# Loading an expert tile's bias row and token metadata from ScalarE's queue instead of SyncE's

## The chip, the cores and the metric

The kernel runs on one core of a Trainium2 chip. The metric is the device time of one execution in microseconds. The profile shows one execution of the program: TensorE (PE, its weight loads as PEld), VectorE (DVE), ScalarE (ACT), GpSimd (POOL) and SyncE (SP), which computes nothing and issues transfers. A name with a q (SPq, ACTq) is an engine's sequencer: there the engine issues a DMA, reads a register or waits.

## What is computed

A graph-convolution block and then a mixture-of-experts block over 2048 tokens of width 256, with 8 experts of hidden width 768 and the best 2 experts for each token:

```
x = x + gnn(layernorm(x), adj, W1, b1, W2, b2)       # two layers, adj is 2048 x 2048
logits = xn @ Wg; top 2 of 8 experts, C = softmax over the 2
h = xn @ W1[e];  g = xn @ W3[e] + b3[e]
out = sum over e of C[e] * ((silu(h) * g) @ W2[e])
x = x + out
```

The change touches only the last three lines.

## The kernel before

Everything up to about 306 us of the profiled execution is the graph part, the gate and the routing: each token's normalized row, its weight and its number are scattered into a DRAM tensor `routed`, one region for each expert, and padding rows close each region. The weights of all experts stay in SBUF, each split into a high and a low fp16 part. What follows is the **expert stage**: 39 tiles of 128 routed rows (`TILES`), of which any may belong to any expert. A small SBUF `table` tells each tile's start row, the place of its weights and its expert, and engines read it into registers while they run.

For tile t, with s = t mod 3 the buffer (`UN` = 3):

- SP transposes the 128 token rows from `routed` into `xt_in[s]` (`load_tile`, L425), three tiles ahead.
- PE computes `hidden(t)`, 18 matmuls with 512 columns into PSUM banks 0 to 2 (L745), and then `down(t-2)`, 18 matmuls with 256 columns (L760). Its sequencer reads the weights' place from the table before each (L766). The loop over tiles goes back every three tiles (L295).
- ACT applies silu in two pieces (`silu`, L945; 512 and 256 columns), when PE has finished banks 0 and 1, and then bank 2.
- DVE adds the bias row `b3_in[s]` to the other half (`gate_g`, L1196, two pieces) and multiplies the halves (`activate`, L1207).
- ACT casts the product to the high part (`act_high`, L793), DVE weighs the rows of tile t-2 by `meta[s]` (`y_weigh`, L1217), and then makes the low part (`act_low`, L1212), which counts `fa_lo` up.
- SP waits for `fa_lo` and transposes both parts within SBUF (`move_act`, L439); `down(t)` waits for it.
- POOL adds the weighed rows to `total` in DRAM with an indirect DMA (L545). It begins each when the one before has landed (`fy_added`).

Two small loads belong to this: the expert's bias row of 768 values, broadcast to 128 partitions (`load_b3`, L434), used three tiles later, and the weight and token number of each row (`load_meta`, L429), used by `y_weigh(t)` two tiles later and then as index by POOL. Each needs a register read of the table first (L433, L416). `load_meta(t)` may overwrite its buffer only when the add of tile t-3 has landed, so a wait for `fy_added` stands ahead of it. Before the change all four transfers are issued by SP, in one order that is written out by hand in SP's `tile` (L442): activations of t, tokens of t+3, bias of t+3, metadata of t. A last copy of `total` to the output (L458) waits for all adds.

Of the kernel before, what the change touches and what calls it, by code (L numbers as in the profile page):

```python
# [23 lines left out]
P = 128  # L24
# [13 lines left out]
TOP = 2  # L38
# [14 lines left out]
def moe_gnn_kernel(nc, x, adj, gnn_w1, gnn_b1, gnn_w2, gnn_b2, wg, w1, w2, w3, b3, out):  # L53
    N, D = x.shape
    E, _, F = w1.shape
    NT, KD, KF = N // P, D // P, F // P
# [7 lines left out]
    ROW = D + 2  # L64
    REG = N + P
    TILES = TOP * N // P + E - 1
    UN = 3
# [14 lines left out]
    routed = nc.dram_tensor("routed_rows", (E * REG, ROW), F32, kind="Internal").ap()  # L82
# [5 lines left out]
    with ExitStack() as ctx:  # L88
# [3 lines left out]
        def sem(name):  # L92
            return ctx.enter_context(nc.semaphore(name))
# [23 lines left out]
        meta = fixed[:, 56:56 + 2 * UN].rearrange("p (s a) -> p s a", s=UN)  # L117
# [39 lines left out]
        def split_before(m):  # L157

            return m + 1 - (SLOTS if m < FEW_SLOTS + SLOTS else SLOTS_LATE)
# [8 lines left out]
        for c in range(NC + 1):  # L168
            free_to = E * EW if c == NC else EXT + c * ADJC
            m = 0  # L170
            while m < E * PIECES:
                e, n = m // PIECES, m % PIECES
# [22 lines left out]
        for name, n in (("st_2", 24), ("mv_2", 8), ("logits", 32), ("best", 32), ("best_ix", 32),  # L195
# [37 lines left out]
        table = gw_2[0:1, 2 * UN * ROW:2 * UN * ROW + 6 * TILES].bitcast(I32).rearrange(  # L233
            "p (a t) -> p a t", a=3)

        free = 2 * KD * N
        b3_in = tu[:, free:free + 2 * UN * F].bitcast(F32).rearrange("p (s f) -> p s f", s=UN)
# [27 lines left out]
        b3_arrived = [sem(f"b3_arrived{s}") for s in range(UN)]  # L265
# [15 lines left out]
        scattered, carried = sem("scattered"), sem("carried")  # L281
        piece_hi, piece_lo = sem("piece_hi"), sem("piece_lo")
        count_mm, pads_known, table_ready = sem("count_mm"), sem("pads_known"), sem("table_ready")
        pad_built, pad_stored = sem("pad_built"), sem("pad_stored")
        meta_arrived = [sem(f"meta_arrived{s}") for s in range(UN)]
# [3 lines left out]
        fy_mm, fy_ready, fy_added, out_stored = sem("fy_mm"), sem("fy_ready"), sem("fy_added"), sem("out_stored")  # L289

        def ffn_tiles(eng, tile):

            for t in range(UN):
                tile(t, t, 0)
            with eng.Fori(1, TILES // UN) as i:  # L295
                for s in range(UN):
                    tile(i * UN + s, s, i)
# [17 lines left out]
        def load_piece(eng, e, n, m):  # L315

            dst = arriving(m)
            if n < 2 * KD:
                w, k = (w1, w3)[n // KD], n % KD
                src = w[bass.ds(e, 1), k * P:(k + 1) * P, :].rearrange("a p f -> (a p) f")  # L320
            else:
                h = n - 2 * KD
                src = w2[bass.ds(e, 1), h * NP * P:(h + 1) * NP * P, :].rearrange(
                    "a (f p) d -> (a p) f d", p=P)
                dst = dst.rearrange("p (f d) -> p f d", f=NP)
            eng.dma_start(dst, src).then_inc(piece_arrived[slot_of(m)[0]], 16)

        def load_last(eng, n):

            eng.wait_ge(piece_lo, split_before((E - 1) * PIECES + n))  # L330
            load_piece(eng, E - 1, n, (E - 1) * PIECES + n)

        def store_pad(eng, e):

            end = eng.value_load(pad_row[:, e:e + 1], min_val=e * REG, max_val=e * REG + N)
            eng.dma_start(routed[bass.ds(end, P), :], pad[:, :]).then_inc(pad_stored, 16)

        AHEAD = NT // 2 - 4

        def block_of(g, first):  # L340
# [25 lines left out]
        @block.sync  # L366
        def _(sp):
            for c in range(NC):
                sp.dma_start(x_all[:, TPC * c:TPC * (c + 1), :], x_t[:, TPC * c:TPC * (c + 1), :]
                             ).then_inc(x_arrived[c], 16)  # L370
            for r in range(TPC):
                sp.dma_start(adj_rows[r], adj[r * P:(r + 1) * P, :]).then_inc(row_arrived[r], 16)
            for r in range(TPC):

                sp.wait_ge(adj_tp, GPC - TPC + (r + 1))
                sp.dma_start(adj_rows[r], adj[(TPC + r) * P:(TPC + r + 1) * P, :]).then_inc(row_arrived[r], 16)
            with sp.Fori(2, NC) as c:
                for r in range(TPC):

                    sp.wait_ge(adj_tp, (c - 1) * GPC + (r + 1) * GPR)  # L380
                    sp.dma_start(adj_rows[r], adj[bass.ds((c * TPC + r) * P, P), :]
                                 ).then_inc(row_arrived[r], 16)

            sp.wait_ge(h_parts, KD * NC)
            for n in range(PIECES):
                if n == 2 * SLOTS - 1:
                    sp.wait_ge(o_ready, KD)
                if n >= SLOTS:  # L390
                    sp.wait_ge(piece_lo, n + 1 - SLOTS)
                load_piece(sp, 0, n, n)
            with sp.Fori(1, FEW_SLOTS // PIECES) as e:
                for n in range(PIECES):
                    sp.wait_ge(piece_lo, e * PIECES + (n + 1 - SLOTS))
                    load_piece(sp, e, n, PIECES + n)

            sp.wait_ge(o_ready, KD * (NC - 1))
            for m in range(FEW_SLOTS, (E - 1) * PIECES):
                sp.wait_ge(piece_lo, split_before(m))  # L400
                load_piece(sp, m // PIECES, m % PIECES, m)

            for n in range(LAST_BY_SP):
                load_last(sp, n)

            sp.wait_ge(pad_built, 1)
            sp.dma_start(total[N:N + P, :], pad[:, 0:D]).then_inc(pad_stored, 16)
            sp.wait_ge(pads_known, 1)  # L410
            for e in range(E):
                store_pad(sp, e)
            sp.wait_ge(table_ready, 1)

            def start_of(t):
                return sp.value_load(table[:, 0, bass.ds(t, 1)], min_val=0, max_val=E * REG - P)  # L416


            first_starts = [start_of(t) for t in range(UN)]
            sp.wait_ge(pad_stored, 16 * (E + 1))  # L420
            sp.wait_ge(scattered, 16 * NT * TOP)
            sp.wait_ge(y_stored, 16 * NC)

            def load_tile(s, start):
                sp.dma_start_transpose(xt_in[:, s].rearrange("p h k w -> p (h k) w"),  # L425
                                       routed_halves[bass.ds(start, P), 0:2 * D]).then_inc(xin_arrived[s], 16)

            def load_meta(t, s):
                sp.dma_start(meta[:, s, :], routed[bass.ds(start_of(t), P), D:ROW]  # L429
                             ).then_inc(meta_arrived[s], 16)  # L430

            def load_b3(t, s):
                e = sp.value_load(table[:, 2, bass.ds(t, 1)], min_val=0, max_val=E - 1)  # L433
                sp.dma_start(b3_in[:, s, :], b3[bass.ds(e, 1), :].rearrange("a f -> (a f)").partition_broadcast(P)  # L434
                             ).then_inc(b3_arrived[s], 16)

            def move_act(t, s):
                sp.wait_ge(fa_lo, t + 1)
                sp.dma_start_transpose(act_tr[s].rearrange("p h f w -> p (h f) w"),  # L439
                                       act_part[s].rearrange("p h f -> p (h f)")).then_inc(act_moved[s], 16)  # L440

            def tile(t, s):  # L442
                move_act(t, s)
                if t + UN < TILES:
                    load_tile(s, start_of(t + UN))
                    load_b3(t + UN, s)
                if t >= UN:
                    sp.wait_ge(fy_added, 16 * t + 16 * (1 - UN))
                load_meta(t, s)

            for t in range(UN):
                load_tile(t, first_starts[t])
            for t in range(UN):
                load_b3(t, t)
            for t in range(TILES):
                tile(t, t % UN)
            sp.wait_ge(fy_added, 16 * TILES)
            sp.dma_start(out.rearrange("(p t) d -> p (t d)", p=P), total[0:N, :].rearrange("(p t) d -> p (t d)", p=P)  # L458
                         ).then_inc(out_stored, 16)
            sp.wait_ge(out_stored, 16)  # L460
# [90 lines left out]
        def _(pe):  # L551
# [87 lines left out]

            beside = {(0, j): [] for j in range(GPC - AHEAD - 2)}  # L640
            for g in range(AHEAD, GPC):
                j = max(g - AHEAD - 2, (g - AHEAD) // 2)
                beside[(0, j)].append(lambda g=g: transpose_group(0, g, True))
# [144 lines left out]
        def _(act):  # L788
# [63 lines left out]

            for g in range(AHEAD, GPC):
                block_high(0, g, True)
# [78 lines left out]
            for c in range(NC):  # L933
                n = SPLIT[c + 1] - SPLIT[c]
                more = c < NC - 1
# [17 lines left out]
                    act.wait_ge(act_moved[s], 16 * nth)  # L953
                high(act_part[s][:, HI, :], act_f, 1.0).then_inc(fa_hi, 1)

            def tile(t, s, nth):
                silu(t)
                act_high(t, s, nth)

            ffn_tiles(act, tile)  # L960


        @block.vector
        def _(dve):
# [70 lines left out]

            for g in range(AHEAD, GPC):
                block_low(0, g, True)
# [222 lines left out]
```

## Times and profile before

| | us |
|---|---|
| median of 3 runs | 590.88 (588.69 to 594.46) |
| the profiled execution | 590.89 |
| its span in the trace | 589.1 |
| PE busy | 511.6 (87%) |
| DVE busy | 300.5 (51%) |
| ACT busy | 206.4 (35%) |
| POOL busy | 138.5 (24%) |

Busy time leaves out what a sequencer does, so SP has no share in it. Matmuls are pipelined, so 87% is not PE at its peak. In the table of slices, PE's clock stands at full speed through nearly the whole expert stage.

### The profile page before, as it was taken

To read this page: it belongs to the slowest core of one execution; us is meant where nothing else is said; L and a number is where in the kernel's file an instruction comes from. 1 tells how busy PE (TensorE), PEld (TensorE's weight loads), DVE (VectorE), ACT (ScalarE), POOL (GpSimd) and SP (SyncE) were. 2 spreads that over 40 slices of the span, in tenths; PEclk is the share of its full clock that TensorE was granted. 3 is DMA by queue.
4 is the path that set the end of the run, shared out by engine and by line. 5 is a ranking of instruction groups with operands and counts; after the bars stand their busy time and mean duration, and the time that the engine had idled before them with its cause. 6 is when DMAs were issued, how large, how long until landed. Compare 5 with 4: busy or idle time off the path is not lost.

```text
span 589.1 us, 10201 instructions
## 1 busy us (share of the span) xinstructions
PE 511.6 (87%) x2943; PEld 294.5 (50%) x2944; DVE 300.5 (51%) x601; ACT 206.4 (35%) x324; POOL 138.5 (24%) x111
## 2 busy tenths in 40 slices
PE   2999999999999999997538969999989899989960
PEld 2776665654654545443313545555545465545540
DVE  6765543440342685767753445555554464455530
ACT  4654443330230737465632323323322233222310
POOL 3600000000000152616360133223222322232231
PEclk9999999999999999999777999999999999999995
DMA  8508634000220675859475789888788879788855
GB/s 307 194 1 339 232 141 145 0 1 0 80 91 13 231 229 173 252 184 337 133 221 123 145 153 166 160 165 160 159 171 152 153 155 179 156 151 171 160 90 158
DMA packets 123641, 91.78 MB, mean 156 GB/s; under 512 B 91968, under 2 KB 111424, under 8 KB 121536
## 3 DMA queue, kind: packets, MB, share of 16 engines
q1 hardware_dynamic: 109280, 75.30, 49.3%
q0 software_dynamic: 7152, 9.34, 9.2%
q10 hardware_dynamic: 7184, 6.83, 3.8%
q8 instruction: 12, 0.20, 0.1%
q14 instruction: 13, 0.11, 0.1%
HBM read 58.38 MB, written 14.72 MB: 124 GB/s over the span
## 4 chain that ended last, share of the span: by engine, by line
SPq 35%; PE 35%; issue 8%; DMA 8%; POOL 7%; DVE 4%; ACT 1%; POOLq 0%; DVEq 0%; ACTq 0%
PE psum L624 21%; SPq L439 11%; SPq L416 9%; SPq L425 8%; POOL routed_rows L521 6%; PE psum L599 5%; PE psum L581 3%; SPq L433 3%; PE psum L614 3%; SPq L434 3%; SPq L429 2%; DMA routed_rows<-rb 2%; DMA row_sums<-rb,fixed 2%; DMA big<-in_L_gnn_W_dram 1%; PE psum L745 1%
## 5 line engine op out<-in xcount | busy, mean ns | idle before, releaser
L745 PE MATMUL psum<-big,gw 128*128 x702 | 160.9, 384 | 20.8 <-issue 14.0
L624 PE MATMUL psum<-big,tu 128*128 128x512 f16 (+1 forms) x768 | 178.4, 379 | 0.1
L545 POOL DMA_INDIRECT row_sums<-rb,fixed x39 | 73.8, 1891 | 198.2 <-DVE rb L1217 167.7
L745 PEld LDWEIGHTS psum<-big,gw 128*128 128x128 f16 x702 | 67.3, 99 | 104.2 <-issue 31.8
L624 PEld LDWEIGHTS psum<-big,tu 128*128 128x128 f16 x768 | 74.8, 98 | 75.5 <-DVE big L970 0.6
L760 PE MATMUL psum<-big,tu 128*128 x702 | 83.1, 273 | 9.7 <-DMA tu<-tu 4.9
L945 ACT ACTIVATE rb<-psum 128x512 f32<-128x512 f32 x78 | 38.2, 490 | 125.6 <-PE psum L745 125.6
L760 PEld LDWEIGHTS psum<-big,tu 128*128 128x128 f16 x702 | 67.5, 98 | 28.8 <-issue 16.4
L970 DVE SCALAR_TENSOR_TENSOR big<-psum,big 128x512 f16<-128x512 f32 (+1 forms) x64 | 44.0, 690 | 45.6 <-ACT big L793 45.6
L1196 DVE SCALAR_TENSOR_TENSOR rb<-psum,tu 128x512 f32<-128x512 f32 x78 | 42.5, 555 | 43.8 <-ACT rb L945 43.4
L1217 DVE TENSOR_SCALAR rb<-psum,fixed 128x256 f32<-128x256 f32 x39 | 18.8, 483 | 86.6 <-DMA fixed<-routed_rows 80.8
L793 ACT ACTIVATE big<-psum 128x512 f16<-128x512 f32 (+1 forms) x64 | 38.0, 597 | 53.5 <-PE psum L599 53.5
L521 POOL DMA_INDIRECT routed_rows<-rb x32 | 39.9, 1248 | 36.8 <-DVE rb L1144 28.3
L1207 DVE SCALAR_TENSOR_TENSOR rb<-rb 128x768 f32<-128x768 f32 x39 | 37.3, 958 | 1.3
L793 ACT ACTIVATE tu<-rb 128x768 f16<-128x768 f32 x26 | 21.9, 842 | 40.8 <-DVE rb L1207 40.8
L970 DVE SCALAR_TENSOR_TENSOR big<-stage,big 128x768 f16<-128x768 f32 x26 | 24.3, 951 | 9.1 <-ACT big L793 9.0
L581 PE MATMUL psum<-gw,tu 128*128 128x256 f16 x192 | 25.1, 291 | 2.7 <-DVE tu L970 1.8
L1212 DVE TENSOR_TENSOR tu<-rb,tu 128x768 f16<-128x768 f32 x26 | 24.7, 952 | 2.2 <-ACT tu L793 2.1
L793 ACT ACTIVATE big<-stage 128x768 f16<-128x768 f32 x26 | 21.3, 837 | 11.7 <-DMA stage<-in_L_ffn_W_dram 8.4
L970 DVE SCALAR_TENSOR_TENSOR big<-tu,big 128x768 f16<-128x768 f32 x21 | 19.7, 950 | 8.8 <-ACT big L793 8.7
L493 POOL IOTA rb<- 1x16 f32 x1 | 0.1, 134 | 101.8 <-PE psum L599 101.8
L581 PEld LDWEIGHTS psum<-gw,tu 128*128 128x128 f16 x192 | 19.4, 104 | 7.6 <-DVE tu L970 2.7
(119 smaller groups left out, 386.2 us busy)
## 6 DMA issues: line engine op xcount, KB each, us to landing
tu<-in_L_ffn_b_dram SPq DMA_DIRECT2D x39, 384.0 KB, 4.0
stage<-in_L_ffn_W_dram SPq DMA_DIRECT2D x26, 384.0 KB, 3.7
big<-in_adj_dram SPq DMA_DIRECT2D x8, 1024.0 KB, 4.9
rb<-in_adj_dram SPq DMA_DIRECT2D x8, 1024.0 KB, 6.3
tu<-in_L_ffn_W_dram SPq DMA_DIRECT2D x17, 384.0 KB, 4.3
big<-in_x_dram SPq DMA_DIRECT2D x4, 512.0 KB, 6.1
rb<-in_x_dram ACTq DMA_DIRECT2D x4, 512.0 KB, 3.9
row_sums<-rb ACTq DMA_DIRECT2D x4, 512.0 KB, 3.2
```

The lines of the kernel that those rows point to most:

```text
L416: return sp.value_load(table[:, 0, bass.ds(t, 1)], min_val=0, max_val=E * REG - P)
L425: sp.dma_start_transpose(xt_in[:, s].rearrange("p h k w -> p (h k) w"), routed_halves[bass.ds(start, P), 0:2 * D]).then_inc(xin_arrived[s] ...
L439: sp.dma_start_transpose(act_tr[s].rearrange("p h f w -> p (h f) w"), act_part[s].rearrange("p h f -> p (h f)")).then_inc(act_moved[s], 16)
L521: nc.gpsimd.indirect_dma_start(out=routed, out_offset=bass.IndirectOffsetOnAxis(ap=slot[:, i:i + 1], axis=0), in_=row[k][:, q, :], in_offs ...
L545: nc.gpsimd.indirect_dma_start(out=total, out_offset=bass.IndirectOffsetOnAxis(ap=token_ix[:, s, 1:2], axis=0), in_=y_out[:, s, :], in_off ...
L581: last = mm(psum[:, UB[n % 2], j * D:(j + 1) * D], acts(jt // TPC, a, k)[:, (jt % TPC) * P:(jt % TPC + 1) * P], gwp[:, layer, b, KD + k, : ...
L624: last = mm(psum[:, SUM[f], :], u[:, a, j, f * P:(f + 1) * P], adj_t[:, bass.ds(c, 1), b, j, :].rearrange("p a w -> p (a w)"), start=False ...
L745: last = mm(psum[:, m, :], xt_in[:, s, a, k, :], w, start=(n == 0), stop=(n == 3 * KD - 1))
L760: last = mm(psum[:, FY, 0:D], act_tr[s][:, a, f, :], w, start=(n == 0), stop=(n == 3 * KF - 1))
L793: return nc.scalar.activation(dst, src, ACT.Copy, scale=scale)
L970: return v.scalar_tensor_tensor(out=dst, in0=src, scalar=scale, in1=hi_part, op0=ALU.mult, op1=ALU.subtract)
L1196: v.scalar_tensor_tensor(out=gated[:, lo * FP:hi * FP].rearrange("p (m w) -> p m w", w=FP), in0=psum[:, lo:hi, FP:2 * FP], scalar=1.0 / S_SUM,
```

## The change

`load_b3` and `load_meta` become helpers that take the engine. SP's `tile` keeps the transpose of the activations and that of the tokens. ACT's `tile` gets the bias load of tile t+3 behind `act_high(t)`, then the wait for `fy_added`, then the metadata load of tile t. The bias loads of the first three tiles stay with SP. ACT's loop is written out so that the last three tiles load no bias, and ACT waits for the routed rows to be complete before its first tile. Tensors, buffers and all other engines are as before.

```diff
             for t in range(UN):
                 load_tile(t, first_starts[t])
             for t in range(UN):
-                load_b3(t, t)
+                load_b3(sp, t, t)
...
             def tile(t, s):
                 move_act(t, s)
                 if t + UN < TILES:
-                    load_tile(s, start_of(t + UN))
-                    load_b3(t + UN, s)
-                if t >= UN:
-                    sp.wait_ge(fy_added, 16 * t + 16 * (1 - UN))
-                load_meta(t, s)
+                    load_tile(s, start_of(sp, t + UN))
...
+        def load_meta(eng, t, s):
+            eng.dma_start(meta[:, s, :], routed[bass.ds(start_of(eng, t), P), D:ROW]).then_inc(meta_arrived[s], 16)
+
+        def load_b3(eng, t, s):
+            e = eng.value_load(table[:, 2, bass.ds(t, 1)], min_val=0, max_val=E - 1)
+            eng.dma_start(b3_in[:, s, :], b3[bass.ds(e, 1), :].rearrange("a f -> (a f)").partition_broadcast(P)
+                          ).then_inc(b3_arrived[s], 16)
...
-            def tile(t, s, nth):
+            def tile(t, s, nth, more):
                 silu(t)
                 act_high(t, s, nth)
-            ffn_tiles(act, tile)
+                if more:
+                    load_b3(act, t + UN, s)
+                if not isinstance(t, int) or t >= UN:
+                    act.wait_ge(fy_added, 16 * t + 16 * (1 - UN))
+                load_meta(act, t, s)
+
+            act.wait_ge(scattered, 16 * NT * TOP)
+            act.wait_ge(pad_stored, 16 * (E + 1))
+            for t in range(UN):
+                tile(t, t, 0, True)
+            with act.Fori(1, TILES // UN - 1) as i:
+                for s in range(UN):
+                    tile(i * UN + s, s, i, True)
+            for t in range(TILES - UN, TILES):
+                tile(t, t % UN, t // UN, False)
```

What SP's queue holds between one transpose of activations and the next, before the change (gw is the table and the token buffer, tu holds the bias rows, fixed the metadata):

```order
L416 TENSOR_LOAD gw
L416 ISA x2
L425 ISA
L425 DMA_TRANSPOSE gw<-routed_rows 128x4x128
L433 TENSOR_LOAD gw
L433 ISA x2
L434 ISA
L434 DMA tu<-in_L_ffn_b_dram 128x768
L416 TENSOR_LOAD gw [waits fy_added]
L416 ISA x2
L429 ISA
L429 DMA fixed<-routed_rows 128x2
```

And the same stretch of SP after the change, with the next transpose of activations as its last row (lines after the change: L339 is the register read, L433 the token transpose, L438 the activation transpose):

```order
L339 TENSOR_LOAD gw
L339 ISA x2
L433 ISA
L433 DMA_TRANSPOSE gw<-routed_rows 128x4x128
L438 DMA_TRANSPOSE tu<-tu 128x12x128 [waits fa_lo]
```

Two register reads, two DMA issues and the wait for `fy_added` have left SP.

ACT within its loop before the change, from the silu of a tile to the wait ahead of the next one:

```order
L945 ACTIVATE rb<-psum 128x512 [waits hg_mm]
L944 REGISTER_ALU
L945 ACTIVATE rb<-psum 128x256 [waits hg_mm]
L950 REGISTER_ALU
L793 ACTIVATE tu<-rb 128x768 [waits act_moved1,act_ready]
L944 ISA [waits act_ready]
```

And after it, from `act_high` (L788) up to the last instruction ahead of the next tile's silu:

```order
L788 ACTIVATE tu<-rb 128x768 [waits act_moved1,act_ready]
L345 ISA
L345 TENSOR_LOAD gw
L345 ISA x2
L346 ISA
L346 DMA tu<-in_L_ffn_b_dram 128x768
L959 ISA
L339 ISA [waits fy_added]
L339 TENSOR_LOAD gw
L339 ISA x2
L342 ISA
L342 DMA fixed<-routed_rows 128x2
```

Both loads now stand between a tile's cast and the next tile's silu.

## Rows read from the trace of the kernel before

**Rows 1.** The page's chain that ended last, by engine: shares of the span.
```profile
SPq 35%; PE 35%; issue 8%; DMA 8%; POOL 7%; DVE 4%; ACT 1%; POOLq 0%; DVEq 0%; ACTq 0%
```

**Rows 2.** Waits, 340 to 580 us, of SP's queue: us in total, times, longest.
```profile
SPq L439 <- DVE rb L1212: 1.5, 1, 1.5
```

**Rows 3.** Timeline of SP: start us, us it took, engine, line, operation, out<-in.
```profile
341.44 1.88 SPq L439 DMA_TRANSPOSE tu<-tu  x1
344.38 1.20 SPq L425 DMA_TRANSPOSE gw<-routed_rows  x1
...
347.48 0.34 SPq L429 DMA_DIRECT2D fixed<-routed_rows  x1
347.86 1.85 SPq L439 DMA_TRANSPOSE tu<-tu  x1
...
550.63 1.47 SPq L439 DMA_TRANSPOSE tu<-rb  x1
```

**Rows 4.** Timeline of PE, hidden of tiles 3, 7, 9, 27, 38 [idle before].
```profile
328.11 4.06 PE L745 MATMUL psum<-big,gw 128*128 x18
...
357.49 4.05 PE L745 MATMUL psum<-big,gw 128*128 x18
...
369.19 4.05 PE L745 MATMUL psum<-big,gw 128*128 x18
...
486.82 4.06 PE L745 MATMUL psum<-big,gw 128*128 x18 [0.73 <-issue]
...
558.32 4.05 PE L745 MATMUL psum<-big,gw 128*128 x18
```

**Rows 5.** Waits, 340 to 580 us, of the other engines: total, times, longest.
```profile
DVE rb L1217 <- DMA fixed<-routed_rows: 74.6, 34, 4.0
...
PE psum L745 <- issue: 13.7, 18, 1.6
```

**Rows 6.** Timeline of one tile's chain over ACT and DVE, 360 to 366 us.
```profile
360.28 0.60 ACT L945 ACTIVATE rb<-psum 128x512 f32<-128x512 f32 x1 [1.76 <-PE psum L745]
...
360.91 0.69 DVE L1196 SCALAR_TENSOR_TENSOR rb<-psum,tu 128x512 f32<-128x512 f32 x1 [1.40 <-ACT rb L945]
...
361.99 0.42 DVE L1196 SCALAR_TENSOR_TENSOR rb<-psum,tu 128x256 f32<-128x256 f32 x1 [0.39 <-ACT rb L945]
362.45 0.96 DVE L1207 SCALAR_TENSOR_TENSOR rb<-rb 128x768 f32<-128x768 f32 x1
...
363.44 0.84 ACT L793 ACTIVATE tu<-rb 128x768 f16<-128x768 f32 x1 [1.48 <-DVE rb L1207]
...
364.46 0.95 DVE L1212 TENSOR_TENSOR tu<-rb,tu 128x768 f16<-128x768 f32 x1
...
366.13 0.60 ACT L945 ACTIVATE rb<-psum 128x512 f32<-128x512 f32 x1 [1.85 <-PE psum L745]
```

**Rows 7.** Timeline of ACT in the routing part: a cast and a DMA issue.
```profile
261.74 0.84 ACT L793 ACTIVATE big<-stage 128x768 f16<-128x768 f32 x1
261.74 0.37 ACTq L874 DMA_DIRECT2D rb<-in_x_dram  x1
```

**Rows 8.** L416, 340 to 556 us: duration ns min/median/max, first and last start.
```profile
L416 SPq TENSOR_LOAD <-gw x67: 264/422/1075, 340.3 to 555.8; - x67
```

**Rows 9.** DMA issues, 340 to 575 us: queue, count, median us to landing.
```profile
row_sums<-rb,fixed POOLq DMA_INDIRECT x37, 5.5
...
tu<-tu SPq DMA_TRANSPOSE x24, 4.6
```

**Rows 10.** Windows view: busy of each engine, PEclk, DMA share, GB/s.
```profile
341.44:550.63 209.19, 189.92 (x1136) 108.69 (x1137) 106.34 (x158) 57.55 (x95) 61.86 (x32) 1.00 0.86 161
```

**Rows 11.** Timeline of the first microseconds: ACT and SP issue side by side.
```profile
2.23 1.06 ACTq L803 DMA_DIRECT2D big<-in_L_gnn_W_dram  x2
2.96 1.07 SPq L372 DMA_DIRECT2D big<-in_adj_dram  x2
```

**Rows 12.** Timeline of DVE near the end: y_weigh of tile 35.
```profile
559.98 0.48 DVE L1217 TENSOR_SCALAR rb<-psum,fixed 128x256 f32<-128x256 f32 x1 [1.59 <-DMA fixed<-routed_rows]
```

More of the change, by code:

```diff
@@ L336, in store_pad, with start_of @@
             eng.dma_start(routed[bass.ds(end, P), :], pad[:, :]).then_inc(pad_stored, 16)
+        def start_of(eng, t):
+            return eng.value_load(table[:, 0, bass.ds(t, 1)], min_val=0, max_val=E * REG - P)
+        def load_meta(eng, t, s):
[4 more added lines that the diff above has]
+                          ).then_inc(b3_arrived[s], 16)
         AHEAD = NT // 2 - 4
@@ L413, in _ @@
             sp.wait_ge(table_ready, 1)
-            def start_of(t):
-                return sp.value_load(table[:, 0, bass.ds(t, 1)], min_val=0, max_val=E * REG - P)
-            first_starts = [start_of(t) for t in range(UN)]
+            first_starts = [start_of(sp, t) for t in range(UN)]
             sp.wait_ge(pad_stored, 16 * (E + 1))
@@ L426, in load_tile @@
                                        routed_halves[bass.ds(start, P), 0:2 * D]).then_inc(xin_arrived[s], 16)
[L428 to L435, printed above, removed]
             def move_act(t, s):
```

## The prediction

> **What bounds the kernel now.** I began with the chain that ended last. SP's queue holds 35% of the span, as much as PE [rows 1], in a kernel in which PE is the engine one would expect to lead. So the next view is what SP waits for. In the expert stage this is nearly nothing: one wait of 1.5 us behind `act_low`, and a shorter one of the same kind [rows 2]. An issuer that never waits through 36 tiles is itself the bound. Its timeline gives the lap: from the activation transpose of tile 3 at 341.44 to that of tile 35 at 550.63 are 32 laps, 209.19 / 32 = **6.54 us a tile** [rows 3].
>
> PE's own lap can be read where it has no idle time: hidden of tile 7 starts at 357.49 and of tile 9 at 369.19, so 11.70 / 2 = **5.85 us** [rows 4]. Over the stage, tile 3 at 328.11 to tile 38 at 558.32, it is 230.21 / 35 = **6.58 us** [rows 4]. The 0.73 us between the two is what a relief of SP can give at most. The clock is no part of it: it is granted at full speed in this stretch [rows 10]. The waits agree on the direction. DVE spends 74.6 us in `y_weigh` waiting for the metadata, which SP issues last in its lap [rows 5]; `act_low`, and so the next activation transpose, stand behind that. PE has 13.7 us of idle time ahead of `hidden` that no other engine explains [rows 5], and I come back to it.
>
> **What the change removes from SP.** In a lap the token transpose ends at 344.38 + 1.20 = 345.58 and the next activation transpose starts at 347.86. The 2.28 us between hold exactly what leaves: two register reads, the bias issue, the metadata issue [rows 3]. SP's lap without them is 6.54 - 2.28 = 4.26 us, under PE's 5.85, so SP will wait for `fa_lo` for some 1.6 us in each tile.
>
> **What it adds to ACT.** The same instructions, so 2.28 us at SP's prices, between the cast `act_high` and the next silu. The trace has no register read on ACT. SP's take 0.26 to 1.08 us [rows 8], and the 2.28 us hold two at 0.27; both at the upper end would make it 2.28 + 2 x 0.8 = 3.9 us. I take 2.4, near the low end, with 0.1 for the loop's register arithmetic, since SP's long reads are those behind its activation transpose and ACT has none of these. In free running the cast starts at 363.44 and the next silu at 366.13, which is 2.69 us, of which the cast takes 0.84 [rows 6]. Does the issuing lie beside the cast, or behind it? In the routing part a cast and a DMA issue of ACT both start at 261.74 [rows 7]: ACT's sequencer goes on while the engine computes. So 2.4 us fit into 2.69. If they came after the cast, silu would be 0.84 + 2.4 - 2.69 = 0.55 us late.
>
> The loop that this closes must be under PE's lap too. First silu piece 0.60, two gate pieces 0.69 + 0.42, product 0.96, some 0.1 of gaps: 2.8 us from silu to the cast's start [rows 6]. With 2.4 us of issuing from there it is 5.2 us beside the cast, 6.0 us behind it, and 6.7 us with slow reads beside the cast. I take 5.2, which is hidden under 5.85.
>
> **The moved wait.** ACT now waits for the add of tile t-3, and the silu of tile t+1 is queued behind that wait; DVE's gate and later PE's reuse of the banks wait for the silu. The add lands 5.5 us after its issue [rows 9]. `y_weigh(t-3)` can run when `down(t-3)` is done, about 3.8 us before `hidden(t)` ends; 0.48 us for it and 0.3 to POOL's issue put the landing at 3.8 - 0.8 - 5.5, that is 2.5 us after `hidden(t)`. ACT reaches the wait at its cast's start, about 1.9 us after `hidden(t)`'s end (357.49 + 4.05 against 363.44 [rows 4, 6]), plus half the issuing, 3.1 us. So the wait costs nothing by some 0.6 us. POOL's own loop is 5.5 + 0.3 = 5.8 us a tile, hardly under 5.85: this cover is thin. When it is gone, silu is late first and PE follows.
>
> **What comes earlier.** Metadata is issued more than one tile ahead of its use, so DVE's wait in `y_weigh` goes. `act_low` follows the cast directly: 1.9 + 0.84 + 0.95, about 3.8 us after `hidden(t)` ends. The activation transpose lands 4.6 us after its issue [rows 9], at 8.4. `down(t)` is due two PE laps less a `hidden` start later, 369.19 + 3.9 - 361.54 = 11.5 us after that end [rows 4]. That is 3 us of slack. The bias row has three tiles.
>
> **The size.** PE's lap will not be 5.85 throughout. Hidden of tile 27 has 0.73 us of idle time with no releaser, and it is the first tile of a turn of the loop [rows 4]. Tile 9 is one too and has none. A turn is three tiles, so this is worth 0 to 0.73 / 3 = 0.24 us a tile; I take 0.12. The DMA engines are 0.86 busy at the present lap [rows 10], 5.6 us of work a tile, which is 93% at 6.05. Transfers will land later at that load, and I add 0.08 us for it, a guess between 0 and the 0.3 at which PE's lap would be 6.3. So 5.85 + 0.12 + 0.08 = **6.05 us**. Over the 35 laps this gives 35 x (6.58 - 6.05) = 18.5 us. At the end `y_weigh` of tile 35 waits 1.59 us for metadata [rows 12], and the last adds follow it one by one; I take 0.9 of this. The stage's start and the last copy stay. The sum is 19.4 us off the profiled execution's 590.9 (span 589.1, and 1.8 around it), which is also the median of the runs: **571.5 us**.
>
> **A rule against the change.** SP's queue is busy through its whole lap, and 2.28 of 6.54 us leave it [rows 3]. The Trainium skill, on the page "DMA: Bandwidth & Descriptors" under "Issuing engines are not separate DMA queues", says that issuing from several engines saves only the sequencer's time, which is usually small beside the DMA. By it the gain would be near zero. The rows weigh more with me: the sequencer's time is the lap here, and the sum stands as it is.
>
> **Rivals.**
>
> *A. ACT is held while SP issues a transpose (slower).* The activation transpose starts 0.84 + 0.95 + 0.1 = 1.9 us after the cast starts, and ACT comes to its metadata issue at about 2.0 us: they meet in every tile. If the issue of one queue must wait for the other's, ACT loses up to the 1.5 to 1.9 us of that instruction [rows 3]. The loop becomes 1.9 + 1.8 + 0.4 (the issue) + 2.8 = 6.9 us, and as ACT's delay delays the next transpose too, they go on meeting. 35 x (6.9 - 6.58) is +11 us: 602, and 597 if only half the laps are so. It decides from a hold of 6.58 - 5.2 = 1.4 us on. For it: at the start, where ACT and SP issue side by side, an issue takes 0.53 us on both [rows 11], against 0.37 alone [rows 7]. Against it: that is 0.16 us, not a whole issue, though none of these is a transpose. No row shows a transpose beside an issue of ACT, so it stays open, and I give it 0.17. The Trainium skill has this mechanism, on "Perfetto Trace Analysis" under "DMA Instruction — HWDGE (DVE, Sync)": the descriptor generator is shared by two sequencers and locked for exclusive use until all descriptors of an instruction are made.
>
> *B. The DMA engines give back half.* At 5.6 us of work a tile [rows 10] bursts of bias, adds and transposes meet; the landings grow past their slack and the lap stays at 6.3: 35 x 0.28 + 0.9 = 10.7, so 580. For it: 0.86 already. Against it: the 3 us of slack. Chance 0.18.
>
> *C. No change.* POOL's add takes over: should adds land 0.8 us later, its loop is 6.6, the present lap, and ACT's wait carries this to silu; 590. Slow register reads on ACT (6.7) would end here too. Against it: SP, which has this wait now, is never held by it [rows 2]. Chance 0.10.
>
> The forecast itself has 0.55, with a range of its own from 564 (5.85 a lap and 1.6 at the end: 590.9 - 25.5 - 1.6) to 578.
>
> **How the numbers follow.** A change of 1% is about what a measurement of this kernel can tell from none: below 585 counts as faster, above 597 as slower. Faster takes the forecast and nearly all of B, 0.72; same takes C and the mild end of A, 0.13; slower the rest of A, 0.15. The range goes from 563, just under PE's floor, to 592, past C: it leaves out A and a little below.
>
> **What would show it.** In the changed kernel SP's queue must wait for `act_low` in nearly every tile. DVE's wait for metadata must be almost gone. `hidden` should come every 6.0 to 6.1 us, with most of PE's idle time at the loop's turns. ACT's DMA issues should take about 0.37 us each; 1.5 us or more would be rival A, with silu starting over 1 us after PE's release. An add that lands after 6 us with ACT's metadata read behind it would be C. Landings of the activation transposes past 7 us and PE waiting for them would be B. The forecast is wrong altogether if SP's lap turns out to be set by the DMA engines and not by its instructions: then its transposes would take longer by what was removed.

## The result and the profile after

| | before | after |
|---|---|---|
| median of the runs | 590.45 us (588.69 to 594.46, 4 runs) | 567.68 us (562.31 to 570.30, 4 runs) |
| the profiled execution, its span | 590.89, 589.1 us | 568.89, 567.1 us |
| PE busy, share of the span | 511.6 us, 87% | 508.2 us, 90% |
| ACT busy | 206.4 us | 206.2 us |

The ratio is 0.9606, with a 95% interval of 0.9562 to 0.9651: 3.9% faster. The forecast was 571.5 us.

The page's chain that ended last, by engine, of the changed kernel (compare [rows 1]):

```profile
DMA 39%; PE 36%; issue 7%; DVE 7%; POOL 5%; ACT 2%; ACTq 1%; POOLq 0%; SPq 0%; DVEq 0%
```

SP's queue held 35% and now holds nothing. Its place has gone to the DMAs, and nearly all of that (34%) is the chain of adds into `total`, each waiting for the one before. The waits of SP's queue, 340 to 550 us (total, times, longest), answer to [rows 2]:

```profile
SPq L438 <- DVE tu L1222: 43.1, 24, 4.4
SPq L438 <- DVE rb L1222: 22.0, 12, 4.4
```

SP now waits for `act_low` in every tile, 65.1 us over 36 of them, 1.8 us each; it had no time to wait before. The timeline of PE shows hidden of tiles 3, 4, 37 and 38, as [rows 4] did:

```profile
331.58 4.06 PE L740 MATMUL psum<-big,gw 128*128 x18
...
337.44 4.05 PE L740 MATMUL psum<-big,gw 128*128 x18
...
530.95 4.05 PE L740 MATMUL psum<-big,gw 128*128 x18
...
536.80 4.05 PE L740 MATMUL psum<-big,gw 128*128 x18
```

From 331.58 to 536.80 are 35 laps, 5.86 us each, against 6.58 before. None of these rows has idle time ahead of it. The windows view of 341 to 540 us gives the same in sums (PE, PEld, DVE, ACT, POOL busy, clock, DMA share, GB/s; compare [rows 10]):

```profile
341.00:540.00 199.00, 198.84 (x1224) 119.06 (x1222) 118.30 (x170) 61.59 (x103) 52.86 (x35) 1.00 0.94 176
```

PE is busy for 198.84 of 199.00 us, and the DMA engines for 0.94 of the time, 0.86 before. The waits of the other engines, 340 to 550 us, answer to [rows 5]:

```profile
POOL row_sums L540 <- DMA row_sums<-rb,fixed: 155.0, 36, 4.9
...
PE psum L755 <- DMA tu<-rb: 3.8, 1, 3.8
...
PE psum L740 <- issue: 0.2, 1, 0.2
```

PE's idle time without a releaser fell from 13.7 to 0.2 us. The one wait of 3.8 us is the last tile's, which has nothing left to hide behind. VectorE's wait for metadata, 74.6 us before, is not in the list any more. POOL, which had mostly waited for VectorE, now waits for its own last add in each tile. Its adds come every (533.01 - 339.87) / 33 = 5.85 us over tiles 1 to 34, so they have no slack either. This trace alone doesn't tell whether PE or the chain of adds sets the floor; the runs with less work on PE, below, do.

One tile over all engines, the timeline from 419 to 423 us (PE's `hidden`, ACT's cast, the issues, the next silu):

```profile
419.45 4.05 PE L740 MATMUL psum<-big,gw 128*128 x18
...
419.55 0.84 ACT L788 ACTIVATE rb<-rb 128x768 f16<-128x768 f32 x1 [1.48 <-DVE rb L1217]
...
420.31 0.35 ACTq L346 DMA_DIRECT2D tu<-in_L_ffn_b_dram  x1
...
421.41 1.56 SPq L438 DMA_TRANSPOSE tu<-rb  x1
421.73 1.56 POOL L540 DMA_INDIRECT row_sums<-rb,fixed  x1 [4.03 <-DMA row_sums<-rb,fixed]
421.77 0.36 ACTq L342 DMA_DIRECT2D fixed<-routed_rows  x1
422.67 0.60 ACT L940 ACTIVATE rb<-psum 128x512 f32<-128x512 f32 x1 [2.28 <-PE psum L740]
```

The bias issue at 420.31 begins within the cast (419.55 to 420.39), and its register read stands ahead of it, so ACT's issuing runs beside the cast. The metadata was issued in the middle of SP's transpose (421.41 to 422.97) and took no longer for that.

The metadata issue ends at 422.13 and the silu starts at 422.67. The row names PE as what ended ACT's idle time, but PE was ready sooner. In the kernel before, silu starts 2.79 or 2.80 us behind the start of `hidden` in every tile of the stage (357.49 and 360.28 in [rows 4, 6]); here it is 422.67 - 419.45 = 3.22. Over tiles 3 to 37 of the changed kernel it is 2.79 to 3.61, 3.09 at the median. Mostly silu follows the end of the metadata issue by 0.13 us, and by 0.54 in the first tile of a turn of the loop, as here. So ACT's issuing, and not PE, releases silu in most tiles, some 0.3 us late. PE loses nothing by it; how much it could bear is read from the run with reads added on ACT, below.

All issues of these two kinds, 340 to 550 us (ns, min/median/max):

```profile
L346 ACTq DMA_DIRECT2D tu<-in_L_ffn_b_dram x32: 349/349/350, 344.1 to 526.0; - x32
```

```profile
L342 ACTq DMA_DIRECT2D fixed<-routed_rows x36: 344/358/405, 339.9 to 544.3; - x36
```

The change was not free at the stage's start, where PE has no `down` work yet:

```profile
323.95 0.87 ACT L940 ACTIVATE rb<-psum 128x512 f32<-128x512 f32 x2 [1.62 <-issue]
...
325.59 4.06 PE L740 MATMUL psum<-big,gw 128*128 x18 [1.51 <-DVE rb L1206]
```

ACT's silu of tile 1 came late behind its own issues, and PE waited 1.51 us for the gate.

### The profile page after: what moved, and what is told of

It reads as the page before. It is cut to its first block, busy times and chain, and to the rows that moved or that the text cites. A ratio compares the mean times of both kernels' runs of the same rounds, so it can differ in the third digit from the quotient of the medians.

```text
span 567.1 us, 10292 instructions
## 1 busy us (share of the span) xinstructions
PE 508.2 (90%) x2943; PEld 297.0 (52%) x2944; DVE 305.3 (54%) x601; ACT 206.2 (36%) x325; POOL 126.0 (22%) x111
## 3 DMA queue, kind: packets, MB, share of 16 engines
q10 hardware_dynamic: 17984, 21.03, 13.7%
## 4 chain that ended last, share of the span: by engine, by line
DMA 39%; PE 36%; issue 7%; DVE 7%; POOL 5%; ACT 2%; ACTq 1%; POOLq 0%; SPq 0%; DVEq 0%
DMA row_sums<-rb,fixed 34%; PE psum L619 21%; POOL routed_rows L516 5%; PE psum L594 5%; PE psum L576 3%; PE psum L609 3%; DMA routed_rows<-rb 2%; PE psum L740 2%; DVE big L980 2%; DMA stage<-in_L_ffn_W_dram 1%; PE psum L708 1%; DVE tu L980 1%; DMA tu<-in_L_ffn_W_dram 1%; PE psum L678 1%; ACT big L788 1%
## 5 line engine op out<-in xcount | busy, mean ns | idle before, releaser
L740 PEld LDWEIGHTS psum<-big,gw 128*128 128x128 f16 x702 | 68.5, 99 | 88.0 <-issue 14.8
L619 PEld LDWEIGHTS psum<-big,tu 128*128 128x128 f16 x768 | 74.9, 98 | 75.4 <-DVE big L980 0.6
L540 POOL DMA_INDIRECT row_sums<-rb,fixed x39 | 61.2, 1570 | 187.1 <-DMA row_sums<-rb,fixed 162.1
L755 PEld LDWEIGHTS psum<-big,tu 128*128 128x128 f16 x702 | 68.9, 98 | 21.2 <-issue 5.0
L788 ACT ACTIVATE big<-psum 128x512 f16<-128x512 f32 (+1 forms) x64 | 38.0, 597 | 53.5 <-PE psum L594 53.5
L788 ACT ACTIVATE tu<-rb 128x768 f16<-128x768 f32 x26 | 21.9, 843 | 41.0 <-DVE rb L1217 41.0
L788 ACT ACTIVATE big<-stage 128x768 f16<-128x768 f32 x26 | 21.3, 837 | 12.7 <-DMA stage<-in_L_ffn_W_dram 9.3
L708 PE MATMUL psum<-ones 128*128 128x512 f16 x42 | 13.6, 494 | 10.8 <-DVE big L980 10.8
L576 PEld LDWEIGHTS psum<-gw,tu 128*128 128x128 f16 x192 | 19.4, 104 | 6.8 <-DVE tu L980 1.9
```

The source lines that it names most:

```text
L540: nc.gpsimd.indirect_dma_start(out=total, out_offset=bass.IndirectOffsetOnAxis(ap=token_ix[:, s, 1:2], axis=0), in_=y_out[:, s, :], in_off ...
L576: last = mm(psum[:, UB[n % 2], j * D:(j + 1) * D], acts(jt // TPC, a, k)[:, (jt % TPC) * P:(jt % TPC + 1) * P], gwp[:, layer, b, KD + k, : ...
L619: last = mm(psum[:, SUM[f], :], u[:, a, j, f * P:(f + 1) * P], adj_t[:, bass.ds(c, 1), b, j, :].rearrange("p a w -> p (a w)"), start=False ...
L740: last = mm(psum[:, m, :], xt_in[:, s, a, k, :], w, start=(n == 0), stop=(n == 3 * KD - 1))
L755: last = mm(psum[:, FY, 0:D], act_tr[s][:, a, f, :], w, start=(n == 0), stop=(n == 3 * KF - 1))
L788: return nc.scalar.activation(dst, src, ACT.Copy, scale=scale)
```

## The experiments

The theory: the kernel before ran at SP's lap of instructions, 6.54 us, and any relief brings it down to PE's lap of 5.85 and no further. The rivals: **M**, that the late metadata held it, through VectorE's wait ahead of `act_low`; **L**, that SP's time counts one for one with no floor; and for what holds the kernel now, ACT's loop or POOL's chain of adds. Ratios are to the kernel before, on the same chip, with 95% intervals.

### One load moved at a time

```diff
 # only_b3: against the changed kernel
                 if t + UN < TILES:
                     load_tile(s, start_of(sp, t + UN))
+                if t >= UN:
+                    sp.wait_ge(fy_added, 16 * t + 16 * (1 - UN))
+                load_meta(sp, t, s)
...
                 if more:
                     load_b3(act, t + UN, s)
-                if not isinstance(t, int) or t >= UN:
-                    act.wait_ge(fy_added, 16 * t + 16 * (1 - UN))
-                load_meta(act, t, s)
```

> Only the bias load moves to ACT; the metadata load and its wait stay last in SP's lap. Theory (SP's lap of instructions was the bound, and it matters only until it is under PE's 5.85 us): SP's lap falls from 6.54 by 0.77 + 0.35 = 1.1 us to 5.4 us, which is under 5.85, so the whole gain is there: 566 to 571 us, hidden every 5.86 us, and SP waits for act_low for some 0.4 us a tile. Rival M (the late metadata was what held the kernel, since VectorE waited 74.6 us for it ahead of act_low): the metadata is still issued last and behind two transposes, so at most half of the gain: 579 us or more. Rival L (every 1 us taken from SP is 1 us of lap, with no floor at PE): half of the gain as well, about 579.

```diff
 # only_meta: against the changed kernel
                 if t + UN < TILES:
                     load_tile(s, start_of(sp, t + UN))
+                    load_b3(sp, t + UN, s)
...
-                if more:
-                    load_b3(act, t + UN, s)
                 if not isinstance(t, int) or t >= UN:
```

> Only the metadata load and its wait move to ACT; the bias load stays with SP. Theory (SP's lap): 6.54 - 0.84 - 0.34 = 5.36 us, under PE's 5.85, so 566 to 571 us, the same as with the bias load alone moved. Rival M (late metadata): also 568, but then the run with the bias load alone must be the slower of the two by 10 us. Rival L (no floor): about 579.

Measured: the bias alone 564.95 us, 0.961 (0.953 to 0.969); the metadata alone 565.81 us, 0.964 (0.956 to 0.973). Each has the whole gain of both together (0.961). Rival L falls. Rival M isn't settled by these two: with the bias alone moved, the metadata is still last in SP's order, but SP's queue runs ahead, and VectorE waits for metadata only once, for 0.5 us. The next run decides on M. The waits of SP's queue in that kernel, 340 to 550 us:

```profile
SPq L438 <- DVE tu L1222: 14.6, 20, 2.5
SPq L438 <- DVE rb L1222: 8.8, 11, 2.5
```

SP waits 23.4 us here (and 2.4 us more for adds, ahead of the metadata) where it waited 65.1 with both loads gone. The difference is slack that the second move bought and nobody used.

### The same instructions in another order

```diff
 # meta_first: against the kernel before
             def tile(t, s):
                 move_act(t, s)
+                if t >= UN:
+                    sp.wait_ge(fy_added, 16 * t + 16 * (1 - UN))
+                load_meta(t, s)
                 if t + UN < TILES:
                     load_tile(s, start_of(t + UN))
                     load_b3(t + UN, s)
-                if t >= UN:
-                    sp.wait_ge(fy_added, 16 * t + 16 * (1 - UN))
-                load_meta(t, s)
```

> The kernel before with one change of order: SP issues the metadata of tile t first behind the activation transpose, ahead of the token transpose and the bias. SP's instructions are the same, so the theory (SP's lap) expects 587 to 592 us, a lap of 6.5 us and SP still without waits, though VectorE's wait for metadata of 74.6 us should shrink to under 15. Rival M (late metadata held act_low and so the next transpose): 568 to 575 us.

Measured: 586.45 us, 1.000 (0.995 to 1.004), no change. VectorE's waits, 340 to 580 us, no longer name the metadata:

```profile
DVE rb L1196 <- ACT rb L945: 80.5, 68, 3.5
DVE rb L1217 <- PE psum L760: 15.6, 22, 6.3
```

And SP's queue has the same lap, (543.03 - 336.70) / 32 = 6.45 us from the activation transpose of tile 3 to that of tile 35, without waits:

```profile
336.70 1.45 SPq L439 DMA_TRANSPOSE tu<-tu  x1
```

```profile
543.03 1.45 SPq L439 DMA_TRANSPOSE tu<-rb  x1
```

A wait of 74.6 us went away and the time did not move. This is the evidence against M.

### Time put back on SP

```diff
 # sp_reads3 (range(3)) and sp_reads6 (range(6)): against the changed kernel
                     load_tile(s, start_of(sp, t + UN))
+                    for _ in range(3):
+                        start_of(sp, t)
```

> The changed kernel with three extra register reads on SP in each tile, each some 0.5 us (0.27 the read, 0.16 and gaps behind it). SP's lap without waits was about 4.2 us in the changed kernel's trace (1.53 + 1.0 + 0.3 + 1.19 + 0.1), so 5.7 with these. Theory (a floor at PE's 5.85): no change, 566 to 571 us, with SP's wait for act_low shrunk from 65 us over 36 tiles to some 10. If SP's time counts one for one: 35 x 1.5 = 52 us slower.

> The changed kernel with six extra register reads on SP in each tile instead of three. SP's lap without waits becomes 4.2 + 6 x 0.5 = 7.2 us, over PE's 5.85. Theory (the longer of SP's lap and PE's): 35 x (7.2 - 5.86) = 47 us slower than the changed kernel, 614 us, after three reads cost nothing that could be told; SP without waits, PE idle for 1.3 us a tile. Rival (what held the kernel before was the load on the DMA engines, and reads are free): 568.

Measured: three reads 569.27 us, 0.968 (0.960 to 0.976); six reads 623.91 us, 1.061 (1.054 to 1.068). The timelines of SP, first with three, then with six:

```profile
423.85 1.93 SPq L438 DMA_TRANSPOSE tu<-rb  x1
426.95 1.19 SPq L433 DMA_TRANSPOSE gw<-routed_rows  x1
429.82 1.99 SPq L438 DMA_TRANSPOSE tu<-tu  x1
```

```profile
418.71 1.45 SPq L438 DMA_TRANSPOSE tu<-tu  x1
421.57 1.25 SPq L433 DMA_TRANSPOSE gw<-routed_rows  x1
426.11 1.45 SPq L438 DMA_TRANSPOSE tu<-rb  x1
```

With six the lap is 7.40 us here (7.2 was expected) and 7.55 in the mean. A read costs 0.55 us: 3.29 us lie between the token transpose's end at 422.82 and the next one at 426.11. The kernel became slower than before, and 10 us slower than the 614 expected: SP was to be without waits, but waited for `act_low` 14 times, 14.9 us in all. The DMA engines were 0.73 busy between 341 and 535 us, less than the 0.86 of the kernel before, so their load doesn't explain the time. With three I expected 5.7 us and no change. The lap is 5.97 here and 6.11 in the mean, because the activation transpose took 1.93 us to issue and not 1.5, and 0.8% of the gain may be gone; the intervals of this run and the changed kernel overlap. So the rule of the longer of two laps holds roughly: the first 1.6 us put back cost under 0.3 us a tile, the next 1.65 us cost 1.44.

### Time put on ACT

```diff
 # act_reads2: against the changed kernel
                 load_meta(act, t, s)
+                for _ in range(2):
+                    start_of(act, t)
```

> The changed kernel with two extra register reads on ACT behind the metadata load of each tile, 0.5 us each. If ACT's issuing runs beside the cast, the loop silu to cast to issuing was 5.2 us by the prediction and becomes 6.2: 35 x 0.3 = 11 us slower than the changed kernel, 579. If it ran behind the cast (6.0), it would be 7.0: +40 us. If ACT's issuing is out of the path altogether: 568.

Measured: 590.12 us, 1.002 (0.998 to 1.007); the whole gain is lost, where 579 us was expected. A lap of the timeline:

```profile
422.33 0.84 ACT L788 ACTIVATE tu<-rb 128x768 f16<-128x768 f32 x1 [1.81 <-DVE rb L1219]
...
423.11 0.34 ACTq L346 DMA_DIRECT2D tu<-in_L_ffn_b_dram  x1
...
424.31 0.35 ACTq L342 DMA_DIRECT2D fixed<-routed_rows  x1
...
426.30 0.87 ACT L940 ACTIVATE rb<-psum 128x512 f32<-128x512 f32 x2 [3.12 <-issue]
...
427.86 4.06 PE L740 MATMUL psum<-big,gw 128*128 x18 [0.62 <-DVE rb L1208]
...
428.98 0.84 ACT L788 ACTIVATE rb<-rb 128x768 f16<-128x768 f32 x1 [1.81 <-DVE rb L1219]
```

The loop is 428.98 - 422.33 = 6.65 us. It splits into 2.33 from the cast's start to the end of the metadata issue, 1.64 from there to silu and 2.68 from silu to the next cast. The middle part is 1.58 us in the mean of the stage and holds the added reads; in the changed kernel the same step takes 0.27 in the mean. So the two reads cost 1.31 us, 0.65 each, where I had taken 0.5. Without them the loop is 2.68 + 2.33 + 0.27 = 5.3 us, some 0.6 under PE's lap. The prediction had 5.2. So ACT's slack is real but small: 0.6 us of further issuing, of which the wait for the adds takes 0.3.

The rows also show what PE can bear. Here `hidden` waits for the gate and starts 427.86 - 426.30 = 1.56 us behind silu. At PE's lap of 5.85 silu may then start up to 5.85 - 1.56 = 4.29 us behind the start of its own `hidden` before the next one is held. In the changed kernel it starts at 3.61 at the latest.

### What holds the kernel next

```diff
 # light_after and light_before: against the changed kernel and the one before
                 for f in range(KF):
-                    for b, parts in ((HI, (HI, LO)), (LO, (HI,))):
+                    for b, parts in ((HI, (HI,)),):
...
```

> The kernel before with the same 12 of 18 matmuls of down left out (the products with a low part are missing). Theory (SP's lap of 6.54 us was the bound): no change beyond a few us at the stage's ends, 583 to 590 us. If PE or its waits were the bound: 35 x 1.4 = 50 us faster.

> The changed kernel with 12 of the 18 matmuls of down left out in each tile (the products with a low part are missing from the output), so PE's lap is 5.85 - 12 x 0.118 = 4.4 us. It asks what holds next. If PE alone set the lap, the next is ACT's loop at 5.2: 35 x 0.65 = 23 us faster than the changed kernel, 545. If POOL's chain of adds, each of which waits for the landing of the one before, is level with PE (5.7 to 5.85 us a tile in the changed kernel's trace), the time hardly moves: 562 to 567.

Measured: the kernel before with the lighter PE 587.49 us, 0.999 (0.996 to 1.001). Taking 1.4 us of matmul out of every tile gave nothing, which is what a lap set by SP alone gives. The changed kernel with it: 559.50 us, 0.951 (0.945 to 0.957), 1% under the changed kernel, with `hidden` every 5.76 us and so far from the 4.4 us that PE would need. Rows of POOL and ACT in its timeline:

```profile
427.89 1.55 POOL L540 DMA_INDIRECT row_sums<-rb,fixed  x1 [3.99 <-DMA row_sums<-rb,fixed]
427.94 0.38 ACTq L342 DMA_DIRECT2D fixed<-routed_rows  x1
...
428.44 0.87 ACT L940 ACTIVATE rb<-psum 128x512 f32<-128x512 f32 x2 [2.04 <-issue]
...
433.49 1.55 POOL L540 DMA_INDIRECT row_sums<-rb,fixed  x1 [4.04 <-DMA row_sums<-rb,fixed]
```

Between 341 and 535 us the adds come every 5.75 us, each waiting for the landing of the last. So the second floor is 0.1 us under PE's. The rows show how it reaches PE: ACT's wait for `fy_added` ends with the same landing that releases POOL, the metadata issue starts 0.05 us after POOL's, and silu stands behind it. The last of this series thins the traffic beside the adds:

```diff
 # light_thin_bias: against light_after
                 if more:
-                    load_b3(act, t + UN, s)
+                    e = act.value_load(table[:, 2, bass.ds(t + UN, 1)], min_val=0, max_val=E - 1)
+                    act.dma_start(b3_in[:, s, 0:96], b3[bass.ds(e, 1), 0:96].rearrange("a f -> (a f)")
+                                  .partition_broadcast(P)).then_inc(b3_arrived[s], 16)
```

> The changed kernel with 12 of 18 matmuls of down left out (the output lacks the products with a low part) and, from tile 3 on, bias loads on ACT of 96 of 768 values to each partition (the rest of a buffer keeps an earlier tile's bias). The instruction count of every engine is that of the run with the light down projection, whose lap was 5.75 to 5.79 us, with POOL waiting for its own adds and the DMA engines 0.96 busy. The bias is about a fifth of the DMA work. If the chain of adds has a length of its own (issue 1.55, landing, 0.7 to the next issue), the lap stays at 5.7. If the adds are slow because they share the DMA engines with the bias and the transposes, adds land sooner than 5.0 us after issue and the lap falls towards ACT's loop of 5.1 to 5.2 us: 15 to 20 us faster than that run.

Measured: 556.00 us, 0.946 (0.943 to 0.948). Its windows view and POOL's waits:

```profile
341.00:535.00 194.00, 159.18 (x814) 76.64 (x811) 114.70 (x172) 58.42 (x102) 55.09 (x35) 1.00 0.79 123
```

```profile
POOL row_sums L540 <- DMA row_sums<-rb,fixed: 141.4, 35, 4.8
```

The DMA share fell from 0.96 to 0.79, and the adds came every 5.62 us instead of 5.75. Taking 0.17 of the engines' time away is worth 0.13 us of lap. The chain of adds has mostly a length of its own.

### The first tiles' loads left to SP

This was meant to beat the changed kernel by taking back the 1.5 us at the stage's start.

```diff
 # head_by_sp (twice, the second time as head_again): against the changed kernel
                     load_tile(s, start_of(sp, t + UN))
+                if t < UN:
+                    load_b3(sp, t + UN, s)
+                    load_meta(sp, t, s)
...
                 if not isinstance(t, int) or t >= UN:
                     act.wait_ge(fy_added, 16 * t + 16 * (1 - UN))
-                load_meta(act, t, s)
+                    load_meta(act, t, s)
...
             for t in range(UN):
-                tile(t, t, 0, True)
+                tile(t, t, 0, False)
```

> The changed kernel with the bias and metadata loads of the first three tiles' turns left to SP, and those of all later tiles on ACT. In the changed kernel's trace the silu of tile 1 starts 1.62 us late behind ACT's issues, and PE's hidden of tile 2 waits 1.51 us for the gate. SP has time for these loads there, since no tile before has filled its queue. Theory: 1 to 1.5 us faster than the changed kernel (0.2%), within what can be told; not slower. If the head's delay is taken up later by POOL's chain: no difference.

Measured: 572.47 us, 0.972 (0.968 to 0.976), slower than the changed kernel, where 1 to 1.5 us less was expected. Its trace has one long stall of PE, early in the stage. So both kernels ran once more, on one chip.

> The changed kernel once more, beside the next run on one chip. Its lap should be 5.85 to 5.87 us again and its ratio to the kernel before 0.956 to 0.965. Its trace should show no stretch in which PE waits over 2 us for an activation transpose before the last tiles.

> The kernel with the first three turns' loads left to SP, once more. In its first trace the laps were 5.85 us from tile 6 on, but at 338 to 353 us transposes took 3.1 and 4.3 us to issue and PE waited 7.25 us for one. If this comes from the handover (tile 2's loads on SP meet the first ones on ACT), it is there again and the kernel is 5 to 7 us slower than the changed kernel. If it was a disturbance of that one execution, the stretch is not there and the two kernels are within 0.5%.

Measured: the changed kernel 564.05 us, 0.960 (0.957 to 0.963); the other 568.19 us, 0.969 (0.965 to 0.973). The difference of 0.9%, 4 to 5 us, is real. The start did gain: from hidden of tile 0 to that of tile 3 it took 17.7 and 17.0 us, against 18.6 and 18.8 in the two traces of the changed kernel. But then PE stalls. Its stalls in its two traces, the first and then the second:

```profile
349.84 4.02 PE L758 MATMUL psum<-big,tu 128*128 x18 [7.25 <-DMA tu<-tu]
```

```profile
337.88 2.86 PE L758 MATMUL psum<-big,tu 128*128 x18 [3.06 <-DMA tu<-rb]
```

The stall is there both times, a few tiles into the stage, just after the loads have passed from SP to ACT, with another size; neither trace of the changed kernel has it. In the first trace the two activation transposes around it took 3.08 and 4.25 us to issue, against 1.5 as a rule:

```profile
337.77 3.08 SPq L438 DMA_TRANSPOSE tu<-tu  x1
...
338.53 0.35 ACTq L346 DMA_DIRECT2D tu<-in_L_ffn_b_dram  x1
...
344.21 4.25 SPq L438 DMA_TRANSPOSE tu<-tu  x1
```

In that stretch both queues carry bias rows and metadata. What makes the transposes slow or late there wasn't settled: in the second trace they issued in 1.4 to 1.6 us and one of them still landed late. Nor is it shown that the handover is the cause. In the kernel before, which has none, PE waits for a transpose at the same place, though for less:

```profile
347.88 2.14 PE L760 MATMUL psum<-big,tu 128*128 x18 [2.15 <-DMA tu<-tu]
```

## Why the prediction was right, and which terms were off

**SP's lap was the bound: shown.** Two ways of taking 1.1 us from it give the full gain, the same instructions in another order give none, time put back costs (with the DMA engines less busy than before), and less work on PE gives the kernel before nothing. The 2.28 us per tile that were to leave did leave.

**The floor is PE's lap: shown, and the added 0.20 us was wrong.** The prediction put 0.12 us for the loop's turns and 0.08 for the DMA load on top of 5.85. The lap is 5.86. The idle times at the turns were not the loop's own: there are 18 in the kernel before, whose loop turns 12 times, 9 of them follow directly on a wait for a late transpose, and in the changed kernel, where these waits are gone, the turns cost nothing. That PE's sequencer loses its lead in such waits would explain it, but isn't shown. The DMA engines reached 0.94, where 0.93 was worked out, but landings kept within the slack (4.7 and 4.5 us at the median for the activation transposes). This term is worth (558.32 - 328.11) - (536.80 - 331.58) = 25.0 us and not 18.5.

**Two smaller terms had the other sign or size.** The prediction left the stage's start alone. From hidden of tile 0 to that of tile 3 it took 17.4 us before (310.73 to 328.11) and 18.6 after (312.94 to 331.58): 1.3 us lost to ACT's issuing, where nothing covers it. In these two executions the stage also began 2.2 us later, ahead of anything that the change touches. This is scatter: in the second execution of the changed kernel the first `hidden` started at 310.40, and over all traces of this case from 306.7 to 312.9. From hidden of tile 38 to the end it was 30.8 and is 30.3 us, so 0.5 us gained and not 0.9. Together 25.0 - 1.3 - 2.2 + 0.5 = 22.0 us, the difference of the spans. The forecast of 19.4 us was near partly by luck: the lap gave 6.5 us more than forecast, and the start's loss, the later beginning and the smaller gain at the end took 3.9 of them back.

**ACT's issuing is beside the cast: right.** The loop was 5.2 by the prediction and 5.3 from the run with added reads. Register reads on ACT take 0.28 us at the median, near the low end that was taken.

**The moved wait costs nothing: right for PE, but the cover was not there.** The prediction gave it 0.6 us of cover on ACT. From the start of the bias issue to that of the metadata issue ACT takes 424.31 - 423.11 = 1.20 us in the kernel with added reads, where POOL waits for VectorE and not for its own adds. In the changed kernel it is 421.77 - 420.31 = 1.46 in the tile shown and 1.5 at the median. So ACT is held some 0.3 us in a tile, for POOL's add is issued late behind its own predecessor. Silu is late by as much: what rival C describes, ACT's wait carrying a late add on to silu, is at work in the small. What hides it is PE's slack, up to 4.29 us behind the start of `hidden`, and no longer ACT's.

**Rival A, ACT held by SP's transposes: did not happen.** ACT's metadata issues took 0.36 us at the median and 0.41 at most, though each of them between 340 and 550 us overlaps the issue of a transpose on SP. The bias issues, which overlap none, took 0.35 us. The condition was right; the hold of 1.4 us is absent. The Trainium skill's account on "Perfetto Trace Analysis", under "DMA Instruction — HWDGE (DVE, Sync)", of a lock held until an instruction's descriptors are made would have put the rest of SP's 1.5 us into the ACT row; here that row is 0.36 us. **Rival B** had the DMA share right and the consequence wrong. **Rival C**, POOL's chain, is the nearest of all: with less work on PE it stands at 5.75 us, 0.1 us under PE's lap. The **rule against the change**, by which the gain would be near zero, did not hold in this kernel: 1.1 us of issuing and reading taken from SP in a tile was worth 3.9%.

## What to carry to other kernels

A sequencer that issues DMAs is an engine with a lap of its own, which busy time doesn't show: add up its issues and register reads over one turn of the loop, and look whether it ever waits. Here it never did, and taking instructions off it helped, but only down to the next lap; half of this change would have bought all of it. The engine that takes the instructions over gets their waits too: ACT's silu now starts 0.3 us late behind the adds, and only PE's slack hides that. A long wait on another engine (74.6 us for metadata) can be a mere consequence, and the test is to move the awaited work earlier with nothing else changed.

## What the runs showed of the hardware that was not expected

- DMA issues on ACT's queue beside a DMA transpose being issued on SP's take nearly their usual time: 358 ns at the median and 405 at most for the metadata, which meets a transpose in every tile, against 349 and 350 for the bias, which meets none.
- The time of a register read depends on its place. The one on SP behind the activation transpose takes 0.88 to 1.18 us in the changed kernel, the same read on ACT 0.27 to 0.29. It is not the engine: the read ahead of the bias load on SP took 0.26 to 0.28 us in the kernel before. The first two from the view of issues, 340 to 550 us (times, ns min/median/max, first and last):

```profile
L339 ACTq TENSOR_LOAD <-gw x35: 273/278/292, 345.0 to 543.7; - x35
L339 SPq TENSOR_LOAD <-gw x33: 884/1003/1178, 341.1 to 528.6; - x33
```

- The issue of one and the same activation transpose has no fixed length. At the median it took 1.5 us in the changed kernel and with six added reads, 1.7 to 1.8 us before (1.31 to 2.45 in all) and 1.9 to 2.0 us with three added reads. SP going without waits doesn't explain it: it did so in the last two, but also with the metadata first, where the issue took 1.5 us. What sets it stays open.
- Leaving the first three tiles' loads to SP, which was to save 1 to 1.5 us, cost 4 to 5 us, through a stall of PE early in the stage whose cause stays open.
